# Plain additions of the lag attention moved from GpSimd to VectorE, its weighting stage pipelined, two layer norms made one

## The diff under test

In `windows`, 27 of 32 plain sums of a group are on VectorE (6 before) and five on GpSimd, each released after a given bond sum. The mask and logit bias enter PSUM by a matmul with the identity; the weights lie in another order; their sum is made by five halving additions; the preparation uses PSUM banks 6 and 7 alone, and its steps and those of the softmax are woven in at other lags. `windows_out` becomes one unrolled pipeline over 64 half sequences. `layernorm` takes two tiles on VectorE straight from PSUM, loads the root's table early, and a flag makes one norm do the work of two. Lines the diff leaves out are changes of shapes and constants.

```diff
-    sums, variance, spread = k.ps[0:2], k.ps[2:4], k.ps[4:6]
+def layernorm(nc, k, src, dst, affine=None, loads=None, twice=False):
+
+
+    sums, variance = k.ps[0:2], k.ps[2:4]
     Q = FT // 4
+    ON_POOL = NF - 2
+
+    def spread(t):
+        at = 4 + 2 * (t % 2)
+        return k.PS[:, at:at + 2, 0:2 * Q]
+
+    def halves(ap):
+        return ap.rearrange("p c (a q) -> p c a q", a=2)
+
+    scale, eps = (1.0 + LN_EPS, k.EPS[:, 7:8]) if twice else (1.0, k.EPS[:, 0:1])
...
+        ROOT = sb("ln_root", [128, 1])
...
-                    for b in range(4):
-                        mm = nc.tensor.matmul(spread[u % 2][:, b * Q:(b + 1) * Q], k.PICK[:, b, :], RS[:, u % 2, :],
-                                              start=True, stop=True)
+                    for i in range(2):
+                        for a in range(2):
+                            rows = slice(64 * a, 64 * a + 64)
+                            mm = nc.tensor.matmul(spread(u)[:, a, i * Q:(i + 1) * Q], k.PICK[rows, i, :], RS[rows, u % 2, :],
+                                                  start=True, stop=True)
...
+            def shift(t):
+                if t < ON_POOL:
+                    act.wait_ge(k.normed, t + 1)
+                else:
+                    act.wait_ge(k.multiplied, t - ON_POOL + 1)
+                for c in range(KC):
+                    nc.scalar.activation(dst[:, c, cols[t]], dst[:, c, cols[t]], ACT.Identity, scale=affine[:, c:c + 1],
+                                         bias=affine[:, KC + c:KC + c + 1]).then_inc(k.shifted, 1)
+
+            nc.scalar.activation(ROOT[:, :], k.EPS[:, 0:1], ACT.Sqrt)
...
+                    nc.scalar.activation(SD[:, u % 2], variance[u % 2][:, 0:Q], ACT.Sqrt, scale=scale, bias=eps).then_inc(k.rooted, 1)
+                if 2 <= t < ON_POOL + 2:
...
+                    nc.scalar.activation(RB[:, u % 2].rearrange("p (a q) -> p a q", a=2), spread(u), ACT.Copy).then_inc(k.copied, 1)
+                if affine and t >= NF:
+                    shift(t - NF)
...
+                for t in range(2, NF):
+                    shift(t)
...
-            for t in range(NF - 1):
...
-            dve.wait_ge(k.copied, NF)
-            nc.vector.tensor_tensor(dst[:, :, cols[NF - 1]], XC[:, NF - 1],
-                                    RB[:, (NF - 1) % 2].unsqueeze(1).to_broadcast([128, KC, FT]),
-                                    ALU.mult).then_inc(k.multiplied, 1)
+            for t in range(ON_POOL, NF):
+                dve.wait_ge(k.spread, t + 1)
+                nc.vector.tensor_tensor(halves(dst[:, :, cols[t]]), halves(XC[:, t]),
+                                        spread(t).unsqueeze(1).to_broadcast([128, KC, 2, 2 * Q]),
+                                        ALU.mult).then_inc(k.multiplied, 1)
...
-    ON_DVE = [4, 9, 14, 19, 24, 29]
-    NPOOL = LAGS - len(ON_DVE)
     PREP = 7
+
+    ON_POOL, AFTER = [18, 19, 22, 23, 31], [13, 14, 17, 18, 27]
...
-        WS = sb("w_weights", [S, GS, LAGS, HEADS])
+        WS = sb("w_weights", [S, GS, KC, LAGS, 8])
+        HALVES = sb("w_half_sums", [S, R, LAGS // 2 * 8])
...
-            return n - sum(i < n for i in ON_DVE)
+            return sum(i < n for i in ON_POOL)
...
-                    pe.wait_ge(k.combined, 2 * x - 2)
+                    pe.wait_ge(k.signed, 2 * x - 2)
...
-                    mm = nc.tensor.matmul(k.ps[m][:, 0:GT], P["state"], MD[:, m, :], start=True, stop=True)
...
+            def strain(x, i):
+                w, wx = (("strain", "wj"), ("nstrain", "wi"))[i]
+                pe.wait_ge(k.evicted, done(x, 3 + i))
+                for m in range(KC):
+                    nc.tensor.matmul(k.ps[6 + m][:, 0:GT], P[w], DP[:, m, :], start=True, stop=False)
+                    mm = nc.tensor.matmul(k.ps[6 + m][:, 0:GT], P[wx], ST[:, m, :], start=False, stop=True)
+                mm.then_inc(k.filled, 1)
 
             def damage(x):
-                pe.wait_ge(k.evicted, done(x, 4))
+                pe.wait_ge(k.evicted, done(x, 5))
                 for m in range(KC):
-                    mm = nc.tensor.matmul(k.ps[2 + m][:, 0:GT], P["wdam"], DP[:, m, :], start=True, stop=True)
+                    mm = nc.tensor.matmul(k.ps[6 + m][:, 0:GT], P["wdam"], DP[:, m, :], start=True, stop=True)
                 mm.then_inc(k.filled, 1)
 
-            def zeros(half, first):
+            def opened(half):
+
+                for m in range(KC):
+                    nc.tensor.matmul(cols(k.ps[4 * half + m]), k.IDENT[:, :], MASK[:, half].unsqueeze(1).to_broadcast([128, GS, S]),
+                                     start=True, stop=False)
+                for m in range(KC):
+                    nc.tensor.matmul(k.ps[4 * half + 2 + m][:, 0:GT], k.ZEROB[:, 0:128], k.ZEROB[:, 0:GT], start=True, stop=False)
+
+            def closed(half):
 
                 for bank in range(4 * half, 4 * half + 4):
-                    mm = nc.tensor.matmul(k.ps[bank][:, 0:GT], k.ZEROB[:, 0:128], k.ZEROB[:, 0:GT], start=first, stop=not first)
+                    mm = nc.tensor.matmul(k.ps[bank][:, 0:GT], k.ZEROB[:, 0:128], k.ZEROB[:, 0:GT], start=False, stop=True)
...
-            strains(0)
+            strain(0, 0)
+            strain(0, 1)
             damage(0)
+            pe.wait_ge(k.offset, 3)
             for g in range(NG):
                 x = g + 1
                 more = x < NG
-                pe.wait_ge(k.evicted, done(g, 6))
-                zeros(0, True)
+                if g:
+                    pe.wait_ge(k.combined, 2 * g - 1)
+                opened(0)
                 quad(g, 0)
+                if more:
+                    disp(x)
+                    turn(x)
+                quad(g, 1)
                 if g:
                     to_positions(g - 1, 0)
                     to_positions(g - 1, 1)
                 if more:
-                    disp(x)
-                quad(g, 1)
+                    average(x)
+                    state(x)
+                quad(g, 2)
                 if g:
                     to_positions(g - 1, 2)
                     to_positions(g - 1, 3)
                 if more:
-                    turn(x)
-                quad(g, 2)
+                    strain(x, 0)
+                    strain(x, 1)
+                quad(g, 3)
                 if more:
-                    average(x)
-                quad(g, 3)
+                    damage(x)
+                    pe.wait_ge(k.evicted, done(x, 6))
+                else:
+                    pe.wait_ge(k.evicted, done(g, 6))
                 if g:
                     pe.wait_ge(k.shifted, GS * g)
-                    pe.wait_ge(k.combined, 2 * g)
-                if more:
-                    pe.wait_ge(k.evicted, done(x, 2))
-                zeros(1, True)
-                quad(g, 4)
-                if more:
-                    state(x)
-                quad(g, 5)
-                if more:
-                    strains(x)
-                quad(g, 6)
-                if more:
-                    damage(x)
-                quad(g, 7)
+                opened(1)
+                for j in range(4, QUADS):
+                    quad(g, j)
...
-                    done_ = nc.scalar.activation(ST[:, :, :], banks(0), ACT.Identity, bias=k.A2B[:, 2:3])
+                    done_ = nc.scalar.activation(ST[:, :, :], banks(6), ACT.Identity, bias=k.A2B[:, 2:3])
                 elif i == 4:
-                    done_ = nc.scalar.activation(whole(ASs, x), banks(2), ACT.Copy)
+                    done_ = nc.scalar.activation(whole(ASs, x), banks(6), ACT.Copy)
                 elif i == 5:
-                    done_ = nc.scalar.activation(whole(BSs, x), banks(0), ACT.Identity, bias=k.A2B[:, 3:4])
+                    done_ = nc.scalar.activation(whole(BSs, x), banks(6), ACT.Identity, bias=k.A2B[:, 3:4])
                 else:
-                    nc.scalar.activation(whole(ADs, x), banks(2), ACT.Copy)
-                    done_ = nc.scalar.activation(whole(BDs, x), banks(2), ACT.Identity, scale=-1.0, bias=k.A2B[:, 4:5])
+                    nc.scalar.activation(whole(ADs, x), banks(6), ACT.Copy)
+                    done_ = nc.scalar.activation(whole(BDs, x), banks(6), ACT.Identity, scale=-1.0, bias=k.A2B[:, 4:5])
...
-            act.wait_ge(k.offset, 2)
+            act.wait_ge(k.offset, 1)
             for g in range(NG):
                 x = g + 1
-                after = {8: [0], 10: [1], 13: [2], 23: [3], 26: [4], 27: [5], 30: [6]} if x < NG else {}
+                after = {6: [0], 8: [1], 10: [2], 12: [3], 14: [4], 16: [5], 18: [6]} if x < NG else {}
                 for n in range(LAGS):
                     inner = U[:, (LAGS * g + n) % SLOTS].rearrange("p a r s -> p (a r) s")[:, :, 0:S - LAG[n]]
                     act.wait_ge(k.added, LAGS * g + n + 1)
-                    if n in ON_DVE:
-                        act.wait_ge(k.gated, len(ON_DVE) * g + ON_DVE.index(n) + 1)
+                    if n in ON_POOL:
```

(268 more changed lines are left out.)

46 lines of the change are left out of this document (6 added, 40 removed).

## What the kernel has to compute

```python
h = h + _L1_attn_ref(_layernorm(h), gamma, beta, ...)      # normalised twice: its own layernorm follows
...
# the lag attention: x (B=32 of 65 tokens, 256 channels), 16 heads, delta = 32
disp = (x @ w_disp + b_disp) per head;  val = (x @ w_val + b_val) per head
disp_win, val_win = windows of the last 32 positions
strain = disp_win - disp[:, :, :, None, :]
state = masked mean over the window of (strain @ w_state + b_state)
bond_act = gelu(strain @ w_strain + b_strain + state_i-term + state_j-term + rel_emb @ w_pos)
bond_logits = (bond_act @ w_bond_out)[..., 0] + b_bond_out[0]
damage_act = gelu(strain @ w_damage + b_damage)
damage = sigmoid((damage_act @ w_damage_out)[..., 0] + b_damage_out[0])
logits = where(cmask, bond_logits - damage * 10.0, -inf)
weights = softmax(logits, axis=-1)
out = einsum('bntd,bntde->bnte', weights, val_win)
return out @ w_cproj + b_cproj
```

## Baseline

| | |
|---|---|
| median of 3 runs | 3003.61 us (2990.62 to 3003.66) |
| the profiled execution | 2995.11 us, span 2993.3 us |
| PE, DVE, ACT, POOL busy | 2361.6, 1603.4, 1253.8, 910.5 us |
| PE clock granted, mean | 0.869 |
| `windows`, first to last bond sum | 1653.5 to 2031.7 us |
| `windows_out`, first to last issue of its loads (7 groups apart) | 2056.1 to 2232.2 us |

### Its profile

The page is one execution under the profiler, slowest core; times in us unless marked ns, Lnnn a source line. Parts: engine busy times, 40 slices in busy tenths (PEclk is TensorE's granted clock), DMA queues, the critical chain, the costliest instruction groups (busy, mean ns, idle before and its releaser), DMA issues. The chain is left out here.

```text
span 2993.3 us, 47324 instructions
## 1 busy us (share of the span) xinstructions
PE 2361.6 (79%) x18590; PEld 1761.0 (59%) x18590; DVE 1603.4 (54%) x2771; ACT 1253.8 (42%) x2216; POOL 910.5 (30%) x687
## 2 busy tenths in 40 slices
PE   7889898787899998399975676766884497899665
PEld 6777776443688886288863555544662143676443
DVE  1777776487456564111123888885336523699201
ACT  2676675343555553111112677772111012455222
POOL 1666774101100001400013768680001001687212
PEclk9999998899999998599986888886666698899687
DMA  5000000570000001345531000001110000000054
GB/s 186 1 1 1 2 1 1 156 175 1 1 2 1 2 2 44 124 164 181 171 114 36 1 15 8 15 15 37 43 43 0 4 1 0 1 2 2 20 171 148
DMA packets 59733, 141.96 MB, mean 47 GB/s; under 512 B 8986, under 2 KB 42044, under 8 KB 55692
## 3 DMA queue, kind: packets, MB, share of 16 engines
q1 hardware_dynamic: 54732, 126.41, 13.9%
q0 software_dynamic: 4800, 12.79, 1.3%
HBM read 96.57 MB, written 42.60 MB: 46 GB/s over the span
## 5 line engine op out<-in xcount | busy, mean ns | idle before, releaser
L166 POOL TENSOR_TENSOR normed_x<-ln_centred,ln_rstd 128x832 f32<-128x832 f32 x40 | 78.0, 1949 | 1216.2 <-ACT ln_rstd L150 1216.2
L1766 POOL TENSOR_TENSOR w_inner<-w_ad,w_bd 128x520 f32<-128x520 f32 (+12 forms) x208 | 272.4, 1345 | 124.5 <-ACT w_bd L1716 90.4
L1634 PE MATMUL banks<-w_inner,attn_logit_weights 128*32 128x220 f32 (+25 forms) x2048 | 147.9, 420 | 113.8 <-ACT w_inner L1743 113.6
L1743 ACT ACTIVATE w_inner<-w_inner 128x1040 f32<-128x1040 f32 (+31 forms) x256 | 210.7, 867 | 60.9 <-DVE w_inner L1814 23.3
L1814 DVE SCALAR_TENSOR_TENSOR w_inner<-w_as,pos_term,w_bs 128x520 f32<-128x520 f32 (+31 forms) x256 | 210.3, 871 | 24.8 <-ACT w_bs L1713 24.8
L287 PE MATMUL banks<-normed_x,weights_a 128*128 128x260 f32 x768 | 210.0, 400 | 7.9 <-PEq L188 7.9
L368 PE MATMUL banks<-normed_x,weights_a 128*128 128x260 f32 x768 | 196.4, 401 | 3.7 <-PEq L188 3.7
L1634 PEld LDWEIGHTS banks<-w_inner,attn_logit_weights 128*32 128x32 f32 x2048 | 104.4, 133 | 144.7 <-ACT w_inner L1743 133.0
L1459 DVE TENSOR_TENSOR tile_hidden<-tile_act,banks 128x256 f32<-128x256 f32 x96 | 40.5, 421 | 275.7 <-ACT tile_act L1337 275.7
L1491 POOL DMA_INDIRECT token_gathered<-expert_rows_out,route_rows_int x51 | 48.1, 944 | 415.9 <-DMA expert_rows_out<-tile_out 401.0
L1272 PE MATMUL banks<-tile_x,weights_b 128*128 128x256 f32 x600 | 146.7, 395 | 19.8 <-issue 19.8
(11 more groups left out here) (337 smaller groups left out, 5632.7 us busy)
## 6 DMA issues: line engine op xcount, KB each, us to landing
weights_b<-in_experts SPq DMA_DIRECT2D x16, 1536.0 KB, 7.2
skewed_weights<-weights_b SPq DMA_DIRECT2D x8, 1576.2 KB
weights_third<-in_experts SPq DMA_DIRECT2D x8, 1536.0 KB, 7.1
tile_rows<-expert_rows_in SPq DMA_DIRECT2D x40, 256.0 KB, 7.1
expert_rows_out<-tile_out SPq DMA_DIRECT2D x40, 256.0 KB, 5.8
wo_weights<-skewed_weights SPq DMA_DIRECT2D x32, 264.1 KB
weights_b<-in_experts SPq DMA_DIRECT2D x11, 641.0 KB, 4.6
patches<-in_patches SPq DMA_DIRECT2D x8, 768.0 KB, 10.4
```

What stands on the lines that cost most here:

```text
L166: nc.gpsimd.tensor_tensor(dst[:, :, cols[t]], XC[:, t], RB[:, t % 2].unsqueeze(1).to_broadcast([128, KC, FT]), ALU.mult).then_inc(k.normed, 1)
L1634: mm = nc.tensor.matmul(cols(k.ps[4 * half + 2 * kind + m])[rows32, :, lag:S], k.LOGW[:, kind, 24 - at:56 - at], rows(U[:, slot, kind], m) ...
L1743: nc.scalar.activation(inner, inner, ACT.Gelu).then_inc(k.gelu0, 1)
L1766: nc.gpsimd.tensor_tensor(U[:, (LAGS * g + n) % SLOTS, 1, :, 0:w], ADs[:, g % 2, :, 0:w], BDs[:, g % 2, :, lag:S], ALU.add).then_inc(k.sub ...
```

## Forecast, written ahead of the run

It took VectorE and where work is woven in to bound the lag loop, with barriers dividing the stages. Loop 32, weighting 60, zeroing 4, norms 26 and 13 made 135 us less: 2868 us, between 2820 and 2918.

## Measured

Change in run time: -5.3%.

| | before | after |
|---|---|---|
| median (range) | 2998.7 us (2990.62 to 3003.66, 4 runs) | 2836.01 us (2829.13 to 2852.2, 4 runs) |
| ratio, 95% interval | | 0.9468 (0.9417 to 0.9518) |
| profiled execution, span | 2995.11, 2993.3 us | 2840.94, 2839.1 us |
| DVE, POOL busy | 1603.4, 910.5 us | 1598.6, 651.4 us |

The account below looks back on a forecast made before the run.

Parts of the forecast that it names:

- three places: Lag loop, weighting and layer norms, all taken to be on the path since barriers divide the stages; 135 us less in sum.
- Weighting, 60 us less, and 4 for the zeroing: Weighting stage: without barriers TensorE always has work, 8 x 7.5 us less; about 4 less for zeroing ahead of the loop.
- the 0.8 that was assumed: Weighting: TensorE's granted clock without barriers, up from 0.64, making its work some 17.5 us a group instead of 22.05 busy.
- VectorE's work in the lag loop, 41 us a group: Lag loop: VectorE, busy 40.3 us a group before, needs about 41 us after taking 21 more plain sums.
- The terms that the prediction names for it: Lag loop, VectorE: 10.5 us of sums added; 2 (combining), about 1 (reduction) and 8 (slowing beside GpSimd) removed.
- A group of 43.5 us, 32 us less for the loop: Lag loop: a group falls from about 47 to 48 us to 43.5, 8 x 4 us less.
- its wait for the tanh: Lag loop: VectorE waits 14.0 us in two groups ahead of combining logits; combining later, the tanh should be ready.
- the way to a slower kernel: Preparation's one bank pair makes ScalarE and TensorE wait for each other; weighting gains only 25; about 3040 us; slower 0.03.
- the 60 that it was priced at: Lag loop, slower case: a group takes 60 us, 100 us more in all, from the preparation's mutual waits.
- Norms, 26 us for the one that went and 13 for the others: Layer norms: one of ten goes with its barrier, 26 us less; the other nine together 13 less.
- the 1.5 assumed: Nine remaining norms: last multiply of 1.97 us reads PSUM beside no GpSimd work, perhaps 1.5 us less each.

## Afterwards

### Why the time fell, and by more than was forecast

The main cause is the weighting of the lag attention as one pipeline instead of eight groups with barriers. It went from 202.4 to 131.6 us, and together with the shorter way to it that is 77 of the 154 us between the profiles. With the loop put back (and the new layout of the weights kept) the kernel took 2939.92 instead of 2836.01 us; with the pipeline kept and the old, strided reads put back it took 2862.51. The pipeline keeps TensorE busy almost without a gap, and its granted clock, 0.64 in a group before, is 0.50 for about the first 35 us of the stage and 1.00 for nearly all of the rest.

The prediction was 2868 us, 135 less than before; 2836 us were measured, inside its range of 2820 to 2918. Its three places were the right ones, but the sum came this close partly by luck: the loop gave 9 us less than forecast, the weighting with the way to it 13 more and the norms about 13 more. The steps:

- **Weighting, 60 us less, and 4 for the zeroing: 71 and 6 were measured.** That the clock would be higher without the barriers was right, and the mean of 0.83 over the stage is near the 0.8 that was assumed. What the step left out is the layout. With the transposes strided as before, the pipeline alone brought 50 us (152.5 us), less than forecast: TensorE's busy time fell from 174.8 to 146.8 us as the mean clock rose from 0.68 to 0.85, and the rest was idle time. Reading the transposes contiguously brought another 21. Eight transposes took 1.11 us strided and 0.64 contiguous at the full clock, but 1.09 at the lower clock even contiguous. In the loop the same layout gained nothing: it made the stage 22 us longer (224.4 against 202.4), as VectorE had to turn the weights and TensorE waited 25 us for what it did after that. So the layout needs the pipeline; the pipeline pays without it. The Trainium skill, SBUF — State Buffer, in the box on cachelines in its section on the DMA port swizzle, says that reads which change to another 16-byte line at each access pay a penalty; the strided transposes here, 64 bytes apart, agree with that, at 1.11 against 0.64 us for eight.
- **VectorE's work in the lag loop, 41 us a group: it was 40.4.** The terms that the prediction names for it add up to 39.8 and not to 41. Taking sums off GpSimd made VectorE's own faster, a bond sum of 480 columns 709 instead of 1756 ns and all of them 624 instead of 871 in the mean, some 8 us a group. That paid for two thirds of the 21 sums it took over, some 12 us; most of the rest came from the second operation that combined the logits (two of 0.98 us a group), which went, and the cheaper sum of the softmax. The Trainium skill, GPSIMD Engine Reference, section Key points, names the shared way to SBUF and operations with two SBUF inputs as a place of contention; the slower bond sums beside GpSimd agree, 1756 against 709 ns.
- **A group of 43.5 us, 32 us less for the loop: 45 us and 23 less were measured.** This step failed. It took VectorE, and its wait for the tanh, for what bounds the loop. That wait did go (from 49.9 to 3.7 us), but another took its place, 29.5 us for the exponential ahead of the softmax's sum. What paces the loop is ScalarE, with 36.8 us of work a group, 46.5 us in all of waits for the preparation's matmuls, and 17.9 us of waits for sums, most of which came late behind the exponential. The loop became shorter because ScalarE's waits for sums fell from 60.2 us, by more than its waits for the preparation rose (from 29.7). Moving the softmax's sum five lag places later took the loop from 355.3 to 336.3 us, 42 below the kernel before, and the kernel to 2814.79 us. In a steady group of that run ScalarE waits for no sum at all, and its 35.9 us of work and 6.3 us of waits for the preparation fill the 42.4 us. Putting all plain sums on VectorE, 1.9 us a group more work for it, cost the loop only 4.0 us. The preparation's matmuls now go through one pair of banks; that this is why ScalarE waits longer for them is likely, but no run gave the second pair back. That the preparation would wait for itself was named as the way to a slower kernel; it came, but a group took 45 us and not the 60 that it was priced at.
- **The sums themselves.** Moving 21 of them was needed: with 26 back on GpSimd, in the new order, the loop took 395.3 us, 40 more, as ScalarE waited up to 6.3 us a group for GpSimd. By this run the lag loop's gain of 23 us is 40 from the move less 17 that the rest of the change costs with the old split. The five sums that stay on GpSimd, released where VectorE turns to PSUM, are worth some 4 us of the loop against none there, which does not stand clear of the noise in the whole kernel's time.
- **Norms, 26 us for the one that went and 13 for the others: the first somewhat too large, the second too small.** The two norms in a row began 23.4 us apart, which is what the one that went had cost. The first norm fell from 19.1 to 15.8 us, 3.3 instead of the 1.5 assumed: 1.9 at its end, where the two last multiplies read PSUM on VectorE, and 1.4 ahead of the first root, whose table load of 1.28 us no longer stands in the way. The 1.4 us ahead of the root were not in the sum. The nine norms that stay fell by some 29 us together. No run undid the norms alone; this rests on the two traces.

What stays open: how much of ScalarE's 46 us of waits for the preparation could go. Placing one part of its matmuls ahead of two transposes took 5 us from the loop in one profile and nothing that could be told from the whole kernel's time.

### What to carry to other kernels

Where a loop has barriers and TensorE is the busy engine of its middle, count the granted clock as part of the barrier's price: here 202 us became 152 by the pipeline alone, and more than half of that was TensorE's busy time. Measure strided operands at the full clock, since at the lower one they cost almost nothing here (eight transposes 1.17 against 1.09 us). When work is moved from one engine to a second, look for what a third waits for: here VectorE took on 21 sums with its busy time unchanged, and ScalarE's order set what was left.

### What was not expected of the hardware

- With TensorE busy in the weighting without a gap (26.00 of 26 us), the clock stood at 0.50 and then rose to 1.00: between 2027 and 2033 us in the changed kernel, near 2050 us in the run that placed one part of the preparation's matmuls earlier. The stage took 131.6 and 140.7 us for the same code. The whole times of the changed kernel range over 23 us (2829 to 2852): the two shorter executions had a mean clock of 0.890, the two longer ones 0.884. That the clock makes that range was not shown.
- Eight 65x65 transposes with their input 64 bytes apart took 1.11 us at the full clock, and in the loop before 1.17 us at the lower one; contiguous ones took 0.64 and 1.09 us.
- Beside GpSimd's sums only ten of the 32 forms of the bond sum were slow (1064 to 1756 ns, for instance 1756 where it now takes 709); the other 22 took 492 to 759 ns.
